# Late layer-norm columns split into two 1/std chains and three stored batches

## What was changed

The single chain for 1/std of groups 3 to 7 becomes two, for groups 3 and 4 and for groups 5 to 7. Means and 1/std go through one tile of three batches: means of 3 and 4; means of 5 to 7 together with 1/std of 3 and 4; 1/std of 5 to 7. GpSimd does the first chain ahead of the first mean broadcasts, and the second behind the broadcast of the first 1/std. VectorE adds means 3 and 4 in a row, and turns the last batch one group later; ScalarE stores it at the end of group 4.

```diff
+LATE_CHAINS = ((3, 5), (5, 8))
...
+        def mean_place(g):
+            return (0, g - LATE) if g < LATER else (1, g - LATER)
+        def rstd_place(g):
+            return (1, 3 + g - LATE) if g < LATER else (2, g - LATER)
...
-            def late_normaliser():
-                pool.wait_ge(moments_ready, GROUPS)
-                late = slice(LATE, GROUPS)
-                m = moments[:, late]
+            def late_normaliser(j):
+                first_g, end_g = LATE_CHAINS[j]
+                n = end_g - first_g
+                pool.wait_ge(moments_ready, end_g)
+                late = slice(first_g - LATE, end_g - LATE)
+                m = moments[:, first_g:end_g]
...
-            pool.wait_ge(mean_stored[0], 64)
+            late_normaliser(0)
+            pool.wait_ge(rows_stored[0], 64)
             spread_mean(3)
             spread_mean(4)
-            late_normaliser()
-            pool.wait_ge(mean_stored[1], 64)
+            pool.wait_ge(rows_stored[1], 64)
             spread_mean(5)
-            pool.wait_ge(rstd_stored, 64)
             pool.wait_ge(s_in_psum, 4)
             spread_rstd(0, 3, 2)
+            late_normaliser(1)
             spread_mean(6)
+            pool.wait_ge(rows_stored[2], 64)
             pool.wait_ge(s_in_psum, 6)
             spread_rstd(1, 5, 2)
             spread_mean(7)
...
             def take_z(g):
                 if g >= LATE:
-                    act.wait_ge(late_rstd_ready, 2)
+                    act.wait_ge(late_rstd_ready, 2 if g < LATER else 4)
...
-            store_means(0, LATE, LATER)
+            store_rows(0, 8)
             normalise(2)
...
             convert(0)
-            store_means(1, LATER, GROUPS)
+            store_rows(1, 20)
             make_h(3)
             for g in range(2, GROUPS):
...
                     take_s(g, 1)
-                    store_rstd()
                 if g + 2 < GROUPS:
                     make_h(g + 2)
+                if g == LATER - 1:
+                    store_rows(2, 12)
...
             def means(i, first_g, end_g):
                 dve.wait_ge(moments_ready, end_g)
...
+                if i == 1:
+                    dve.wait_ge(late_rstd_ready, 2)
+                    nc.vector.tensor_copy(columns[:, 1, 3:5, :], rstd[:, LATE:LATER, :]).then_inc(columns_ready, 1)
...
             def turn_rstd():
-                dve.wait_ge(late_rstd_ready, 2)
-                nc.vector.transpose(rstd_rows[:, :], rstd[:, :, :].rearrange("p g q -> p (g q)")).then_inc(rstd_turned, 1)
+                dve.wait_ge(late_rstd_ready, 4)
+                nc.vector.tensor_copy(columns[:, 2, 0:3, :], rstd[:, LATER:GROUPS, :]).then_inc(columns_ready, 1)
+                turn(2, 4)
...
             take_mean(3)
+            take_mean(4)
             for g in range(2, GROUPS):
                 b_side(g)
-                if g + 2 < GROUPS:
+                if LATER <= g + 2 < GROUPS:
                     take_mean(g + 2)
                 take_low(g - 1)
-                if g == 2:
-                    turn_rstd()
                 if g in SUMS:
                     a_side(SUMS[g])
+                if g == LATE:
+                    turn_rstd()
                 if g >= LATE:
                     take_s(g)
```

More of the change, by code:

```diff
@@ L63, in gnn_kernel @@
     KC = D // P
-    mean_dram = nc.dram_tensor("mean_dram", (GROUPS * 4, P), F32, kind="Internal").ap()
-    rstd_dram = nc.dram_tensor("rstd_dram", (GROUPS * 4, P), F32, kind="Internal").ap()
+    rows_dram = nc.dram_tensor("rows_dram", (3, 32, P), F32, kind="Internal").ap()
     rd_dram = nc.dram_tensor("rd_dram", (BLOCKS, 2 * COLS), F32, kind="Internal").ap()
@@ L102, in gnn_kernel @@
         shift = sb("shift", [P, GROUPS, 4], F32)
[L103 to L110, removed]
+        late_a = sb("late_a", [P, GROUPS - LATE, 4], F32)
+        late_b = sb("late_b", [P, GROUPS - LATE, 4], F32)
+        late_var = sb("late_var", [P, GROUPS - LATE, 4], F32)
+        late_guess = sb("late_guess", [P, GROUPS - LATE, 4], F32)
+        columns = sb("columns", [P, 3, 8, 4], F32)
+        rows = sb("rows", [P, 3, 32], F32)
         mean_wide = sb("mean_wide", [P, 2, COLS], F32)
@@ L199, in gnn_kernel @@
         late_cleared = sem("late_cleared")
[L200 to L203, removed]
+        columns_ready = sem("columns_ready")
+        rows_ready = sem("rows_ready")
+        rows_stored = [sem(f"rows_stored{i}") for i in range(3)]
         mean_landed = [sem(f"mean_landed{g}") for g in range(GROUPS)]
@@ L211, in gnn_kernel @@
         late_rstd_ready = sem("late_rstd_ready")
-        rstd_stored = sem("rstd_stored")
         rstd_landed = [sem(f"rstd_landed{i}") for i in range(3)]
@@ L379, in normaliser @@
                 nc.gpsimd.tensor_tensor(shift[:, g, :], mean_neg[:], rstd[:, g, :], ALU.mult).then_inc(shift_ready, 1)
-            def late_normaliser():
-                pool.wait_ge(moments_ready, GROUPS)
-                late = slice(LATE, GROUPS)
-                m = moments[:, late]
+            def late_normaliser(j):
[4 more added lines that the diff above has]
+                m = moments[:, first_g:end_g]
                 nc.gpsimd.tensor_tensor(late_a[:, late], m[:, :, :, 1], m[:, :, :, 4], ALU.subtract)
                 nc.gpsimd.tensor_tensor(late_b[:, late], m[:, :, :, 2], m[:, :, :, 5], ALU.add).then_inc(late_sums_ready, 1)
-                pool.wait_ge(late_sums_ready, 1)
+                pool.wait_ge(late_sums_ready, 2 * j + 1)
                 nc.gpsimd.tensor_scalar(late_var[:, late], late_b[:, late], 1.0 / D, EPS, ALU.mult, ALU.add)
@@ L390, in late_normaliser @@
                                         ALU.mult).then_inc(late_sums_ready, 1)
-                pool.wait_ge(late_sums_ready, 2)
+                pool.wait_ge(late_sums_ready, 2 * j + 2)
                 nc.gpsimd.tensor_tensor(late_a[:, late], late_guess[:, late], late_guess[:, late],
                                         ALU.mult).then_inc(late_between_ready, 1)
-                pool.wait_ge(late_between_ready, 1)
+                pool.wait_ge(late_between_ready, j + 1)
                 nc.gpsimd.tensor_tensor(late_var[:, late], late_a[:, late], late_var[:, late],
@@ L396, in late_normaliser @@
                                         ALU.add).then_inc(late_var_ready, 1)
-                pool.wait_ge(late_var_ready, 1)
-                nc.gpsimd.tensor_tensor(late_guess[:, late], late_var[:, late], half_neg[:, :].rearrange("p (g q) -> p g q", g=1)
-                                        .broadcast_to([P, GROUPS - LATE, 4]),
+                pool.wait_ge(late_var_ready, j + 1)
+                nc.gpsimd.tensor_tensor(late_guess[:, late], late_var[:, late],
+                                        half_neg[:, :].rearrange("p (g q) -> p g q", g=1).broadcast_to([P, n, 4]),
@@ L400, in late_normaliser @@
                                         ALU.pow).then_inc(late_guess_ready, 1)
-                pool.wait_ge(late_guess_ready, 1)
+                pool.wait_ge(late_guess_ready, j + 1)
                 for i in range(2):
-                    target = (late_guess, rstd)[i]
+                    target = late_guess[:, late] if i == 0 else rstd[:, first_g:end_g]
                     nc.gpsimd.tensor_tensor(late_a[:, late], late_var[:, late], late_guess[:, late],
                                             ALU.mult).then_inc(late_newton_ready, 1)
-                    pool.wait_ge(late_newton_ready, 3 * i + 1)
+                    pool.wait_ge(late_newton_ready, 6 * j + 3 * i + 1)
@@ L407, in late_normaliser @@
                     nc.gpsimd.tensor_tensor(late_b[:, late], late_a[:, late], late_guess[:, late],
                                             ALU.mult).then_inc(late_newton_ready, 1)
-                    pool.wait_ge(late_newton_ready, 3 * i + 2)
+                    pool.wait_ge(late_newton_ready, 6 * j + 3 * i + 2)
                     nc.gpsimd.tensor_scalar(late_a[:, late], late_b[:, late], -0.5, 1.5,
                                             ALU.mult, ALU.add).then_inc(late_newton_ready, 1)
-                    pool.wait_ge(late_newton_ready, 3 * i + 3)
@@ L413, in late_normaliser @@
-                    nc.gpsimd.tensor_tensor(target[:, late], late_a[:, late], late_guess[:, late],
+                    pool.wait_ge(late_newton_ready, 6 * j + 3 * i + 3)
+                    nc.gpsimd.tensor_tensor(target, late_a[:, late], late_guess[:, late],
                                             ALU.mult).then_inc(late_rstd_ready, 1)
-                    pool.wait_ge(late_rstd_ready, i + 1)
+                    pool.wait_ge(late_rstd_ready, 2 * j + i + 1)
             def spread_mean(g):
@@ L419, in spread_mean @@
                     pool.wait_ge(mean_added, g - LATER + 1)
+                i, slot = mean_place(g)
                 pool.dma_start(mean_wide[:, (g - LATE) % 2, :],
-                               mean_dram[4 * g:4 * g + 4].rearrange("(o q) n -> o (q n)", o=1).broadcast_to([P, COLS])).then_inc(mean_landed[g], 16)
```

(29 more changed lines are left out.)

## What the kernel has to compute

```python
h = relu(layernorm(x))                       # per row: (x - mean) / sqrt(var + 1e-5)
mask = (adj > 0).astype(x.dtype)
deg = mask.sum(axis=1, keepdims=True)
agg = mask @ h / maximum(deg, 1)
self_f = h @ W_self + b_self
nb_f = agg @ W_nb + b_nb
out = x + relu(concat([self_f, nb_f]) @ W_comb + b_comb)
```

## Where the time went without the edit

| what | value |
|---|---|
| time, median of 3 runs | 282.88 us (282.4 to 284.05) |
| profiled execution: time, span | 282.37 us, 280.6 us |
| busy: PE, DVE, ACT, POOL | 270.6, 236.0, 172.6, 42.6 us |
| L545 `convert`, ACT, mean of one | 2000 ns |
| L712 `take_low`, DVE, mean of one | 2019 ns |
| L531 `take_high`, ACT, mean of one | 1688 ns |
| L718, L719, L721, L723 of `a_side`, DVE, mean of one | 685, 685, 686, 692 ns |
| mean_wide<-mean_dram, issue to landing, median | 4.2 us |

### Profiler output for the unedited kernel

The page is one execution under the profiler, slowest core; times in us unless marked ns, Lnnn a source line. Parts: engine busy times, 40 slices in busy tenths (PEclk is TensorE's granted clock), DMA queues, the critical chain, the costliest instruction groups (busy, mean ns, idle before and its releaser), DMA issues.

```text
span 280.6 us, 3915 instructions
## 1 busy us (share of the span) xinstructions
PE 270.6 (96%) x1468; PEld 161.7 (58%) x1468; DVE 236.0 (84%) x413; ACT 172.6 (62%) x137; POOL 42.6 (15%) x97
## 2 busy tenths in 40 slices
PE   7999997699999999999999999999999999999994
PEld 7867665366876874444444444444444444478883
DVE  3897965889498999799869799997979999798986
ACT  2537484976488766656658655665865667585140
POOL 2572593300000031010010000002000000200000
PEclk9999999989999999999999999999999999999999
DMA  7995795892424699999999999999999999994122
GB/s 271 423 374 207 249 401 213 251 354 109 152 92 207 225 354 330 402 423 412 368 397 353 420 425 388 409 392 397 376 418 425 381 403 385 417 350 181 40 106 81
DMA packets 16171, 88.11 MB, mean 314 GB/s; under 512 B 2264, under 2 KB 2776, under 8 KB 7960
## 3 DMA queue, kind: packets, MB, share of 16 engines
q1 hardware_dynamic: 12528, 76.55, 69.9%
q0 software_dynamic: 3344, 11.29, 11.3%
q10 hardware_dynamic: 280, 0.02, 0.1%
HBM read 83.63 MB, written 4.23 MB: 313 GB/s over the span
## 4 chain that ended last, share of the span: by engine, by line
PE 83%; DVE 5%; DMA 4%; POOL 4%; issue 2%; ACTq 0%; SPq 0%; DVEq 0%; POOLq 0%
PE bank L1010 58%; PE bank L989 8%; PE bank L966 7%; PE bank L951 6%; DMA h_t<-rstd_dram 2%; DMA mask<-w_near 2%; PE bank L908 1%; POOL late_guess L398 1%; DMA rstd_dram<-rstd_rows 1%; DVE moments L620 1%; POOL late_b L407 1%; POOL late_var L388 1%; DVE w_all L803 1%; DVE w_all L800 1%; PE bank L1041 1%
## 5 line engine op out<-in xcount | busy, mean ns | idle before, releaser
L1010 PE MATMUL bank<-mask,ops 128*128 128x512 f16 (+1 forms) x896 | 171.1, 352 | 0.0
L545 ACT ACTIVATE mask<-raw,steep_bias 128x2048 f16<-128x2048 int32 x64 | 125.4, 2000 | 46.6 <-PE bank L1010 42.2
L1010 PEld LDWEIGHTS bank<-mask,ops 128*128 128x128 f16 x896 | 87.4, 98 | 82.2 <-issue 0.6
L718 DVE TENSOR_TENSOR mask<-mask 128x1024 f16<-128x1024 f16 x32 | 21.9, 685 | 7.8 <-ACT mask L545 7.8
L989 PE MATMUL bank<-mask,ops 128*128 128x256 f16 x224 | 25.6, 273 | 1.9 <-DVE mask L721 1.9
L989 PEld LDWEIGHTS bank<-mask,ops 128*128 128x128 f16 x224 | 21.7, 98 | 7.4 <-issue 2.9
L723 DVE TENSOR_TENSOR mask<-mask 128x1024 f16<-128x1024 f16 x32 | 22.1, 692 | 1.1
L966 PE MATMUL bank<-xs,w_all 128*128 128x512 f32 x40 | 19.9, 644 | 2.6 <-DVE xs L677 2.6
L721 DVE TENSOR_TENSOR mask<-mask 128x1024 f16<-128x1024 f16 x32 | 21.9, 686 | 0.0
L719 DVE TENSOR_TENSOR mask<-mask 128x1024 f16<-128x1024 f16 x32 | 21.9, 685 | 0.0
L734 DVE TENSOR_TENSOR counts<-counts,counts_pair 128x1024 f16<-128x1024 f16 x27 | 18.7, 692 | 0.9
(11 more groups left out here) (141 smaller groups left out, 222.3 us busy)
## 6 DMA issues: line engine op xcount, KB each, us to landing
raw<-adj_t SPq DMA_DIRECT2D x64, 1024.0 KB, 7.9
parts<-x_t POOLq DMA_DIRECT2D x3, 1024.0 KB, 9.4
raw<-x_nat SPq DMA_DIRECT2D x5, 512.0 KB, 9.6
xs<-x_turned SPq DMA_DIRECT2D x5, 512.0 KB, 10.3
out<-parts POOLq DMA_DIRECT2D x8, 256.0 KB, 6.9
xs<-x_nat SPq DMA_DIRECT2D x3, 512.0 KB, 6.5
h_t<-rd_dram POOLq DMA_DIRECT2D x3, 512.0 KB, 8.3
mean_wide<-mean_dram POOLq DMA_DIRECT2D x5, 256.0 KB, 4.2
```

Source lines behind the costliest of these rows:

```text
L545: nc.scalar.activation(mask[:, u % RING, A11:A22 + 1, s * COLS:(s + 1) * COLS], raw[:, step % RAWS, :].rearrange("p (q n) -> p q n", q=4), ...
L718: nc.vector.tensor_tensor(m[:, S1], m[:, A21], m[:, A22], ALU.add).then_inc(s1_ready, 1)
L1010: last = nc.tensor.matmul(product_out(b, p), ops[:, o, t, part, :], mask[:, u % RING, slot, left:left + WIDTHS[b]], start=(t == 0 and part ...
```

## On the chip

The kernel now needs 0.67% less time.

| | before | after |
|---|---|---|
| time, median of 12 runs each | 282.85 us (282.31 to 284.5) | 280.94 us (279.98 to 283.78) |
| ratio, 95% interval | | 0.9933 (0.9906 to 0.9959) |
| profiled execution: time, span | 282.37, 280.6 us | 280.6, 278.8 us |
| mean granted clock of that execution | 0.994 | 0.997 |
| busy: PE, DVE, ACT, POOL | 270.6, 236.0, 172.6, 42.6 us | 268.7, 236.2, 172.5, 46.1 us |

What follows compares the result with a forecast made beforehand. TensorE, 96% busy, was taken as the limit. Of 1.88 + 2.57 + 1.80 = 6.25 us lost, about 5.2 come back and 1.4 are given back: 282.9 - 5.2 + 1.4 = 279.1 us, range 276.8 to 282.0.

Steps and rivals of the forecast that it cites:

- the first wait: TensorE's 1.88 us wait in the sums of unit 0, behind 1/std of all late groups; forecast to nearly go.
- a slow `make_s(4)`: `make_s(4)` takes 5.40 us at granted clock 0.78, a later one 3.60; 1.80 us counted as lost.
- z of 3 forecast some 4 us earlier: ScalarE no longer stands 4.50 us before the relu of group 4, so z of 3 comes some 4 us earlier.
- I expect the second to shrink to 1 us: TensorE's 2.57 us wait at `make_s(4)` for the self term of group 3, forecast to shrink to 1 us.
- a wait of 0.7 us for VectorE's own work: Group 5 was forecast to wait about 0.7 us for VectorE, which has less slack after the change.
- The mean of 7: Lands near 68 us; VectorE waits for it before `take_low(4)` and the self term of 5, costing TensorE some 0.7 us.
- the 1.4 us forecast: Total time given back: about 0.7 us at group 5 and some 0.7 us through the mean of 7.
- my strongest way to no gain: DMA share 0.94, last batch lands 3 us later, `make_s(6)` stands 3.5 us, clock falls again (1.8 us): 283 us.

## Looking back

### Why the prediction was right in direction and twice too large

**The main cause.** The kernel became faster by 0.67% because 1/std of groups 3 and 4 is ready at 28.3 us in place of 43.4, so that neither VectorE's sums of unit 0 nor ScalarE's relu of group 4 stands behind it. In the traces this is 2.05 us between the first sums and z of 4, about the whole gain. Two runs take the nearest other causes away: with the two means taken apart again, the rest of the change left in, the kernel took 281.02 us, the same gain; and in the kernel before, with VectorE's sums of unit 0 put ahead of the turning of 1/std, the first wait was gone, but TensorE waited 3.04 us at z of 4 and the kernel took 284.04 us against 283.03. (1/std was even 1.9 us later there, so that run shows that another order of VectorE's work does not replace an early 1/std, and not what the first wait is worth by itself.) What pays is the early 1/std, not the order of the adds. No run holds 1/std of 3 and 4 back in the changed kernel; that step rests on the two traces.

**Right: where TensorE lost time.** I put the losses at two waits, 1.88 and 2.57 us, and at a slow `make_s(4)`. The first went as forecast, with z of 3 forecast some 4 us earlier and measured 3.9 (42.91 us against 46.82). The broadcast of 1/std of 3 and 4, forecast to land at 43 to 46 us, landed at 49.8 and was still in time.

**Wrong: "I expect the second to shrink to 1 us".** It stayed 2.58 us. I counted VectorE's work ahead of the self term of 3, the turning among it, as work, and gave the turning no wait. But the turning waits for GpSimd's second chain, which took 10.6 us, and VectorE, free at 50.11 us in place of 53.46, stood 1.85 us there. With the turning moved behind the self term the wait fell to 1.11 us. With the mean of 6 issued ahead of the chain as well it was gone; there VectorE did not wait for the mean of 5 either, which had cost it 1.18 us in the run with the turning moved alone. So without the wait of the turning the forecast of 1 us is about right. The prediction gave the end of the second chain no time. The first chain, 8 columns wide, took 6.4 us, the second, 12 wide, 10.6. Of the 4.2 us between them 0.64 is the width of one operation, the power (1.66 and 2.30 us); most of the rest is GpSimd's small operations stretching while VectorE works (0.21 us becomes 1.87). Without that the second chain, begun at 41.30, would have ended near 48.3 us (an estimate: 6.4 and 0.64 us later), before VectorE came to the turning.

**Half right: what is given back.** I gave group 5 a wait of 0.7 us for VectorE's own work; it was 1.27, because VectorE also stood 1.68 us for the mean of 6, which goes out behind the same chain. The mean of 7, forecast to land near 68 us and to cost TensorE 0.7, held VectorE 0.46 us at 67 us and cost TensorE nothing: `make_s(6)` started without a wait. So the 1.4 us forecast and the 1.2 that were lost in the traced execution agree by luck. The batch stored late, which my strongest way to no gain was built on, did no harm.

**Wrong in size: the clock.** I counted 1.8 us as coming back in full, because the clock would not fall at `make_s(4)`. In the traced execution it did not fall, and that stretch took 1.69 us less; but 1.22 us went again at `make_s(5)`, which now waited for VectorE. With the two means taken apart again `make_s(4)` took 5.40 us, and `make_s(5)` waited for nothing: from the first sums to `make_s(5)` 21.34 us, against 20.73 in the traced execution of the change and 23.24 before. The kernel before shows the same. Of its 23 executions beside the experiments, seven had a mean clock of 0.997 to 1.0 and took 282.5 us in the median, and the sixteen others 282.75 (in the mean 282.5 and 283.3). So a clock that does not fall was worth well under 1.8 us in that kernel. The slow stretch and VectorE's lateness overlap: in the traced execution before, VectorE had the first half of the self term of 4 done at 66.2 us, and `make_s(5)`, which needs it, began at 66.27, so a faster `make_s(4)` would only have waited there. Besides, eleven of twelve executions of the change had a mean clock of 0.994 or less, which is the traced kernel before's, though the mean does not say where the clock fell. Where VectorE is less late the clock counts for more: with the mean of 6 issued ahead of the chain, four executions at 0.998 or more took 278.6 us in the median and the five others 280.8.

With the mean of 6 ahead of the chain and the turning behind the self term, the kernel took 279.28 us (ratio to before 0.984, 0.979 to 0.989). That is close to the forecast 279.1 us, but not by its terms: in that trace the second wait was gone altogether, while `make_s(5)` waited 1.87 us and took 5.40.

### What to carry to other kernels

Splitting a long chain of small operations helps only if nothing urgent stands behind its second half: look on every engine in program order at what follows each part, and put what is already computed (a broadcast, a product) ahead of the wait for the rest. A wait taken away at one place is worth what the next place on the same dependency allows: moving only the turning behind the self term cost 2.6 us against the change, issuing only the mean of 6 ahead of the chain gained 1.2, both together 1.7 (the intervals of the last two overlap). When a chain runs beside a busy neighbour, size it from rows where the neighbour was as busy as it will be.

### What the runs showed of the hardware

GpSimd's operations on a few columns can take as long as the VectorE instruction beside them. In the kernel after, line 411 on 128x12 took 1.87 us while VectorE's `take_low`, two inputs from SBUF, ran from 48.08 to 50.11, and 0.21 us three microseconds later with VectorE waiting. In the kernel before with VectorE's sums put ahead of the turning, operations near the end of the chain took 0.55 to 0.65 us beside the sums and 0.23 when VectorE stood still; with an edit to VectorE alone the chain ended 1.9 us later, though it had begun only 0.15 us later. The Trainium skill, "SBUF — State Buffer", section "Who interferes with whom", says that a VectorE instruction with two SBUF inputs contends with a GpSimd instruction that reads SBUF, and that whichever issues second is blocked; these rows agree.

Transfers were slower where the load was higher: the store of the second batch took 6.04 us at a DMA share of 1.0, and the broadcast of 1/std of 3 and 4 took 9.1 from issue to landing at a share of 0.88. The kernel before had 3.11 us at 0.45 for its store of 1/std and 5.01 at 0.74 for its broadcast. That the load is the reason is argued from these four, not shown.

The granted clock did not follow the length of the wait ahead of it: `make_s` took 5.40 us behind waits of 1.87, 2.12, 2.57, 2.92 and 4.25 us, and 3.70 behind waits of 0.70, 1.11, 1.27, 1.99 and, once, 2.58.
